# One stage for the queries and the cross attention of a Perceiver-style layer, with half of x in front of the weights

### Which function is being tuned?

```python
x = x + xattn(_layernorm(x), ctx, mask)        # x (2, 512, 512), ctx (2, 8192, 512), mask (512, 8192)

def xattn(query, key, mask):
    q = query @ Wq + bq
    k = key @ Wk + bk
    v = key @ Wv + bv
    scores = where(mask, q @ k.T / sqrt(512), -inf)
    return softmax(scores) @ v
```

### What does the change do?

`queries` is dissolved into `cross_attention`: one program block, no common end between the two. The order and the form of the work in front of the first score change:

- The DMA queue gets bq and bk as eight rows of 128 (before: each broadcast to 128 partitions), the first half of x, Wq, Wk, the second half of x, then all four mask tiles (each has its own buffer), Wv and bv. The context blocks 0 and 1 are issued as soon as the list of live blocks is set.
- VectorE measures the first half of x, and ScalarE normalises it, before they split the weights. The second half is measured between the products of M. ScalarE does the normalisation as an activation; before, VectorE did it.
- Wk bq and Wq bk come from 16 matmuls with two columns of bias as weights (`side`). Before, VectorE computed them as eight row products.
- c comes from 16 matmuls whose weights are the two columns `chl`, read by 512 columns of xnT, and it is turned and read in the first block of keys. Before, it took 64 matmuls whose weights were tiles of xnT.
- Two of the four mask tiles are folded on GpSimd by adds, the others reduced on VectorE.
- x + bv and the split of Wv run on GpSimd after its work for the first block of keys. Before, they ran in `queries`.
- The semaphores of the stage are cleared and handed back together at its end.

```diff
+def reusable_last(nc, sems):
+    numbers = [(sem.name, sem.num) for sem in sems]
+    nc.clear_and_free_semaphores(sems)
+    for name, num in numbers:
+        nc.release_semaphore(nc.alloc_semaphore(name=f"{name}_cleared", num=num))
...
 # sync
+                for i, n in enumerate(("bq", "bk")):
+                    sp.dma_start(brow[i * DC:(i + 1) * DC], io[n].rearrange("(c p) -> c p", p=P)).then_inc(b_in, 16)
+                xs = io["x"].rearrange("b (t p) d -> b p t d", p=P)
+                sp.dma_start(x[:, 0:QT], xs[0]).then_inc(x_in[0], 16)
+                for i, n in enumerate(("Wq", "Wk")):
+                    sp.dma_start(wraw[:, i], io[n].rearrange("(c p) e -> p c e", p=P)).then_inc(w_in[i], 16)
+                sp.dma_start(x[:, QT:NT], xs[1]).then_inc(x_in[1], 16)
+                for t in range(QT):
+                    sp.dma_start(mask_rows[t], io["mask"].rearrange("(t p) k -> t p k", p=P)[t]).then_inc(mask_in[t], 16)
+                sp.dma_start(T["latent"][:, 0:DC], io["Wv"].rearrange("(c p) e -> p c e", p=P)).then_inc(wv_in, 16)
...
+                count = blocks(sp)
                 load(0)
-                count = taken(sp, load)
+                load(1)
...
 # gpsimd
+                for t in (1, 2):
+                    pool.wait_ge(mask_in[t], 16)
+                    words = mask_rows[t].bitcast(I32).rearrange("p (b w) -> p b w", b=NB)
+                    n = KB // 8
+                    while n >= 2:
+                        link(pool.tensor_tensor(words[:, :, 0:n], words[:, :, 0:n], words[:, :, n:2 * n], ALU.add))
+                        n //= 2
+                    pool.tensor_copy(red_pair[:, t - 1], words[:, :, 0:2]).then_inc(red_p, 1)
...
-                count = taken(pool, step)
+                count = blocks(pool)
+                pool.wait_ge(c_ready, 2)
+                step(1)
+                pool.wait_ge(c_read, 1)
+                pool.memset(acc[:, 6:8], 0.0).then_inc(state_set, 1)
+                pool.wait_ge(bv_in, 16)
+                for t in range(NT):
+                    link(pool.tensor_tensor(x[:, t], x[:, t], bv[:], ALU.add))
+                pool.wait_ge(wv_in, 16)
+                pool.tensor_copy(T["Wvhi"][:], T["latent"][:, 0:DC]).then_inc(wv_split, 1)
...
+                taken(pool, count, step)
...
 # tensor (the turns of the weights come first, as before)
+                def side(w):
+                    n = 0
+                    for e in range(DC):
+                        for a in range(2):
+                            ins = pe.matmul(ps[0:2, GB + w], bcol[:, (1 - w) * DC + e], wT[a][w][e], start=n == 0,
+                                            stop=n == 2 * DC - 1)
+                            n += 1
+                    ins.then_inc(side_ready, 1)
...
+                side(0)
+                pe.wait_ge(w_lo, 2 * DC)
+                side(1)
+                product(0)
+                product(1)
...
+                turn_norm(0)
+                turn_norm(1)
+                product(2)
+                turn_norm(2)
+                turn_norm(3)
+                product(3)
+                pe.wait_ge(m_lo, DC)
+                for i in range(2 * DC):
+                    query(i)
+                    if i < DC:
+                        turn_norm(QT + i)
+                    if i == DC - 1:
+                        pe.wait_ge(red_v, 2)
+                        pe.wait_ge(red_p, 2)
...
+                        ins.then_inc(any_ready, 1)
+                pe.wait_ge(chl_ready, 1)
+                for half in range(2):
+                    n = 0
+                    for d in range(DC):
+                        for h in (xnThi, xnTlo):
+                            ins = pe.matmul(ps[0:2, MB + half], chl[:, d], h[:, d, half * 512:half * 512 + 512], start=n == 0,
+                                            stop=n == 2 * DC - 1)
+                            n += 1
+                    ins.then_inc(c_ready, 1)
...
 # scalar
+                deviation(0)
+                for t in range(QT):
+                    normed(t)
+                for i in range(2 * DC):
+                    weights_hi(i)
...
 # vector
+                for t in range(QT):
+                    moments(t)
+                variance(0)
+                scales(0)
+                for i in range(2 * DC):
+                    weights_lo(i)
+                product_lo(0)
+                for t in range(QT, NT):
+                    moments(t)
+                variance(1)
+                product_lo(1)
+                side_columns()
...
+                for i in range(2 * DC):
+                    query_lo(i)
+                    if i < DC:
+                        norm_lo(QT + i)
+                    if i == 1:
+                        seen(3)
+                    if i == DC - 1:
+                        live_blocks()
...
 # program
-                queries(nc, T, io)
-                cross_attention(nc, T, io)
+            cross_attention(nc, T, io)
+            reusable_last(nc, T["front_sems"])
```

More of the change, by code:

```diff
@@ L60, in apart, with cross_attention @@
     eng.sem_inc(waited, 1)
[L63 to L81, removed]
-    with ExitStack() as ctx:
[L83 to L92, removed]
+def cross_attention(nc, T, io):
+    with ExitStack() as ctx:
+        m = Mem(nc, ctx, T["front_sems"])
+        ps, x, ident, acc = T["ps"], T["x"], T["ident"], T["acc"]
+        m_run, l_run = T["m_run"], T["l_run"]
+        xn = acc
+        ghi, glo = m.sb("g_hi", [P, DC, B * S], F32R), m.sb("g_lo", [P, DC, B * S], F32R)
+        wThi, wTlo = ghi, glo
+        live = m.sb("live", [P, NB + 2], I32)
+        with ExitStack() as early:
+            e = Mem(nc, early)
+            mask_a = e.sb("mask_rows_a", [P, 2, KEYS], U8)
+            wraw = e.sb("wraw", [P, 2, DC, D])
+            mask_b = e.sb("mask_rows_b", [P, 2, KEYS], U8)
+            Mhi, Mlo = (e.sb(f"M_{h}", [P, DC, D], F32R) for h in ("hi", "lo"))
+            xnThi, xnTlo = (e.sb(f"xnT_{h}", [P, DC, B * S], F32R) for h in ("hi", "lo"))
+        mask_rows = [mask_a[:, 0], mask_a[:, 1], mask_b[:, 0], mask_b[:, 1]]
+        raw = m.sb("ctx_raw", [P, B, KC, D])
+        cThi, cTlo = m.sb("ctxT_hi", [P, B, DC, KB], F32R), m.sb("ctxT_lo", [P, B, DC, KB], F32R)
+        chi = m.sb("ctx_hi", [P, B, KC, D], F32R)
+        clo = m.sb("ctx_lo", [P, B, KC, D], F32R)
+        bias = m.sb("mask_bias", [P, QT, KB])
+        pThi, pTlo = (m.sb(f"probsT_{h}", [P, 2, KB], F32R) for h in ("hi", "lo"))
+        p = m.sb("probs", [P, 2, KB])
+        mask = m.sb("mask_block", [P, QT, KB], U8)
+        rmax = m.sb("rmax", [P, NT])
+        shift, corr, rsum = (m.sb(n, [P, NT, NB + 1]) for n in ("shift", "corr", "rsum"))
+        sides = p[0:2]
+        crow = acc[0:2, 6:8].rearrange("p t d -> p (t d)")
+        bv, brow = m.sb("bv_rows", [P, D]), m.sb("bias_chunks", [2 * DC, P])
+        bcol, bprod = m.sb("bias_columns", [P, 2 * DC, 2], F32R), m.sb("bias_products", [P, DC])
+        colsum, wgcol, bb = m.sb("colsum", [P, 2, DC]), m.sb("g_bias", [P, DC]), m.sb("bb", [P, 1])
@@ L93, in queries @@
         chl = m.sb("wqbk_halves", [P, DC, 2], F32R)
-        cpair, csum = m.sb("c_pair", [P, NT, 2]), m.sb("c_sum", [P, NT])
+        c = m.sb("c", [P, NT])
         stats, mv = m.sb("stats", [P, NT, 6]), m.sb("mv", [P, NT, 2])
-        varp, std, rstd = (m.sb(n, [P, NT]) for n in ("varp", "std", "rstd"))
+        varp, std, rstd, offset = (m.sb(n, [P, NT]) for n in ("varp", "std", "rstd", "offset"))
         red, act_f = m.sb("red", [P, QT, NB]), m.sb("act_f", [P, NB])
+        red_pair = m.sb("red_pair", [P, 2, NB, 2])
@@ L100, in queries @@
         order, total = m.sb("order", [P, NB]), m.sb("total", [P, 1])
[L102 to L106, removed]
+        b_in, bv_in, wv_in, wv_split = m.sem("b_in"), m.sem("bv_in"), m.sem("wv_in"), m.sem("wv_split")
+        w_in, x_in = [m.sem("wq_in"), m.sem("wk_in")], [m.sem("x_in0"), m.sem("x_in1")]
+        mask_in = [m.sem(f"mask_in{t}") for t in range(QT)]
+        ones_set, iota_set, ident_set = m.sem("ones_set"), m.sem("iota_set"), m.sem("ident_set")
         pool_step, dve_step = m.sem("a_pool_step"), m.sem("a_dve_step")
-        var_ready, std_ready, xn_ready = m.sem("var_ready"), m.sem("std_ready"), m.sem("xn_ready")
+        b_turned, b_split, side_ready, side_copied = m.sem("b_turned"), m.sem("b_split"), m.sem("side_ready"), m.sem("side_copied")
+        side_turned, bias_col, chl_ready = m.sem("side_turned"), m.sem("g_bias_ready"), m.sem("chl_ready")
+        var_ready, std_ready, offset_ready, xn_ready = (m.sem(n) for n in ("var_ready", "std_ready", "offset_ready", "xn_ready"))
         w_turned, w_hi, w_lo = m.sem("w_turned"), m.sem("w_hi"), m.sem("w_lo")
@@ L349, in cross_attention @@
-def cross_attention(nc, T, io):
-    with ExitStack() as ctx:
-        m = Mem(nc, ctx)
-        ps, ident, ghi, glo, live = T["ps"], T["ident"], T["ghi"], T["glo"], T["live"]
-        m_run, l_run, acc, c = T["m_run"], T["l_run"], T["acc"], T["c"]
```

(244 more changed lines are left out.)

272 lines of the change are left out of this document (51 added, 221 removed).

### What does the profiler show before the change?

One profiled execution on the slowest core, in us unless ns is written; L12 is line 12 of the kernel. 1 busy time (PEld: TensorE's weight loads), 2 busy tenths in 40 slices (PEclk: granted clock), 3 DMA queues, 4 the chain that ended last, 5 costly groups with the idle time before them and its releaser, 6 DMA issues. The chain is left out here.

```text
span 980.2 us, 13516 instructions
## 1 busy us (share of the span) xinstructions
PE 883.5 (90%) x4736; PEld 743.3 (76%) x4736; DVE 485.0 (49%) x1032; ACT 242.8 (25%) x512; POOL 276.3 (28%) x230
## 2 busy tenths in 40 slices
PE   3497899999998997699994979999999999989997
PEld 2386788888886855555553769999999999957886
DVE  4973344444444745556542876223223223247777
ACT  2120332233332226256562330000000000042221
POOL 0601632222221100422221222343343525003333
PEclk9797799999999998589996889999999999999999
DMA  8040401111110002544512210212122120000001
GB/s 327 5 140 36 150 9 55 43 53 43 53 43 1 1 0 76 130 99 104 126 35 68 65 34 11 86 43 78 50 63 65 45 84 0 0 1 1 22 22 43
DMA packets 49737, 56.62 MB, mean 58 GB/s; under 512 B 5536, under 2 KB 34080, under 8 KB 49184
## 3 DMA queue, kind: packets, MB, share of 16 engines
q1 hardware_dynamic: 47648, 55.89, 19.1%
q0 software_dynamic: 2048, 0.20, 0.2%
HBM read 41.20 MB, written 2.10 MB: 44 GB/s over the span
## 5 line engine op out<-in xcount | busy, mean ns | idle before, releaser
L1368 DVE SCALAR_TENSOR_TENSOR acc<-ps,w,acc 128x384 f32<-128x384 f32 x128 | 78.7, 618 | 180.7 <-PE ps L1445 180.7
L1095 DVE CUSTOM_DVE_ANT_0 ps<-ps,tri 128x128 f32<-128x128 f32 (+3 forms) x128 | 62.4, 506 | 54.0 <-PE ps L962 53.8
L1445 PE MATMUL ps<-expert_hi,xn3T_hi 128*128 128x384 f32 x256 | 87.4, 341 | 0.0
L1445 PE MATMUL ps<-expert_hi,xn3T_lo 128*128 128x384 f32 x256 | 87.2, 341 | 0.0
L1445 PE MATMUL ps<-expert_lo,xn3T_hi 128*128 128x384 f32 x256 | 87.2, 340 | 0.0
L1445 PE MATMUL ps<-Wv_hi,xn3T_hi 128*128 128x384 f32 x256 | 85.6, 335 | 0.0
L1445 PE MATMUL ps<-Wv_hi,xn3T_lo 128*128 128x384 f32 x256 | 85.6, 334 | 0.0
L1445 PE MATMUL ps<-Wv_lo,xn3T_hi 128*128 128x384 f32 x256 | 85.6, 334 | 0.0
L1659 DVE SCALAR_TENSOR_TENSOR x<-ps,w,x 128x512 f32<-128x512 f32 x96 | 68.3, 749 | 19.6 <-PE ps L1564 19.6
L962 PE MATMUL ps<-k,q 96*128 96x128 f32 (+3 forms) x128 | 54.2, 437 | 17.2 <-DMA k<-kT_hi 10.1
L1574 ACT COPY qkT<-ps 128x512 f32<-128x512 f32 x4 | 2.2, 594 | 261.2 <-PE ps L1515 261.2
(11 more groups left out here) (315 smaller groups left out, 2172.5 us busy)
## 6 DMA issues: line engine op xcount, KB each, us to landing
ctx_raw<-in_ctx_dram SPq DMA_DIRECT2D x10, 1024.0 KB, 5.1
mask_rows<-in_mask_dram SPq DMA_DIRECT2D x4, 1024.0 KB, 9.5
q<-qT_hi SPq DMA_DIRECT2D x32, 128.0 KB, 2.4
k<-kT_hi SPq DMA_DIRECT2D x32, 128.0 KB, 2.7
expert_raw<-in_qp_dram SPq DMA_DIRECT2D x16, 256.0 KB, 2.9
expert_raw<-in_kp_dram SPq DMA_DIRECT2D x16, 256.0 KB, 3.3
expert_raw<-in_vp_dram SPq DMA_DIRECT2D x16, 256.0 KB, 3.8
expert_out_raw<-in_op_dram SPq DMA_DIRECT2D x16, 256.0 KB, 4.3
```

The source lines that it names most:

```text
L1095: dve.tensor_tensor_reduce(out=ps[:, ROW + t % 2, 0:n], in0=ps[:, ROW + t % 2, 0:n], in1=tri[:, S - n:S], scale=1.0, scalar=LOWEST, op0=AL ...
L1368: dve.scalar_tensor_tensor(out=y[:, t], in0=ps[:, (t + 4) % 8, 0:Q3], scalar=w[:, t, bass.ds(r * 2 + (j - 2), 1)], in1=y[:, t], op0=ALU.mu ...
L1445: ins = pe.matmul(ps[:, (t + 4) % 8, 0:Q3], a[:, d, tile(t)], b[j][:, d], start=i == 0, stop=i == 3 * DC - 1)
```

### What were the times without the change?

| what | value |
|---|---|
| device time, median of 3 runs (lowest to highest) | 984.33 us (978.96 to 984.71) |
| profiled execution: its time, its span | 982.08 us, 980.2 us |
| busy TensorE (PE), VectorE (DVE), ScalarE (ACT), GpSimd (POOL) | 883.5, 485.0, 242.8, 276.3 us |
| PE busy in 30 to 40 and 40 to 50 us, with the granted clock as a share of full speed | 2.79 us at 0.76, 3.24 us at 0.50 |
| PE busy in 90 to 100 and 100 to 110 us, with the granted clock | 2.53 us at 0.50, 7.96 us at 0.50 |
| PE busy in 200 to 300 us, with the granted clock | 100.0 us at 1.00 |
| eight turned tiles of x or of weights: PE for two of them, ACT for one, DVE for one | 1.94, 0.59, 0.69 us |
| one of the eight g products: start to start | 2.72 us |
| landing of a 1 MB context load after its issue, median | 5.3 us |

### What was expected?

TensorE is busy without a gap from 200 us, so only the road to the first score can move: 22 us earlier plus about 2 us of clock, 984 - 24 + 1, about 961; predicted 960 us, range 951 to 969.

### What happened to the run time?

Change in run time: -3.0%.

The kernel now takes 952.75 us (median of 4 runs, 950.2 to 954.68) where it took 982.97 us (4 runs, 978.96 to 984.71). The ratio is 0.9697, with a 95% interval of 0.9657 to 0.9736. The profiled execution took 950.2 us, and its span is 948.3 us. The profiled execution is the fastest of the four.

A forecast was written before the change was run, and what follows sets the result against it.

The forecast's parts named there:

- this hole: Before the first score: VectorE's row product lasts 9.26 us beside GpSimd's bv add; TensorE idles 13.97 us, returning at half clock.
- both causes: Before the first score: context issued near 68, landed by 74, hiding a 7.47 us wait; c in 16 matmuls, about 4 us.
- the road to the first score: TensorE's work up to the first score: M from about 30, g to 73.5, c to 77.5, score near 83 instead of 105.34.
- its sum of 961: Whole kernel: 984 - 24 + 1, about 961 us.
- x in front of the weights: Kernel start: x loads first, weights split only from about 15 us, M begins at about 30 instead of 24.27.
- The clock at the boundary: Between the two program blocks: TensorE waits 7.47 us for the context and turns it at half clock.
- the 2 us that were booked for first scores at full clock: At the first scores: about 2 us more gain because they no longer run at half clock.
- The way to slower: In the attention: GpSimd's folds, bv and Wv (some 10 and 17 us) hold VectorE up; about 988 us; slower 0.02.
- The 1 us allowed for clearing the semaphores and for the folded mask tiles: Clearing semaphores and small waits on folded mask tiles: perhaps 1 us given back.

### Why the prediction held, and where its steps missed

- **The main cause.** The kernel went from 982.97 to 952.75 us. Half of that was a wait of TensorE for VectorE: VectorE's row products, each with two SBUF inputs, stood still while GpSimd's instructions ran (9.26 us beside an add of 9.27 us; 0.69 us without it). In the kernel before, delaying GpSimd's add and its split of Wv until the four row products were done brought it from 982.25 to 966.34 us with nothing else changed. The prediction named this hole, and its stall of 13.97 us plus the half clock behind it, rightly.
- **The other half.** It is the context load, hidden behind g and c, and c as 16 matmuls of 512 columns: with both undone the changed kernel took 966.2 us, against 951.98 us as it is. With the context load alone held back it took 960.34 us, and with c alone as 64 matmuls again 957.83 us. The prediction had both causes. The two halves, measured in different kernels, are 15.9 and 14.2 of the 30.2 us.
- **The step that missed: the road to the first score.** The prediction walked it to 83 us and the trace shows 77.25 us, or 78.15 in a second profile of the changed kernel. It let the products of M start near 30 us; they started at 27.05. It had put the end of the weights' turns at 24.5 us, and the 16 side matmuls, which follow them, began at 22.50, before the last low halves of the weights were done (24.19). For the side matmuls it allowed 5.5 us; they took 4.55 in one profile and 5.50 in the other, so that part is chance. From there to g it allowed 17 us and the trace shows 15.2, and for g and its turns 26.5 against 25.9. The context was issued at 62.14 us, not 68. These surpluses are 5.75 of the 8 us by which its sum of 961 was too high. Another 1 us is the time it started from (984, where four runs have 982.97), and what is left lies within the spread of the runs (950.2 to 954.68).
- **Idle time of TensorE behind the cross attention.** The prediction took TensorE to be busy without a gap from 200 us on, and the text ahead of it put most of the idle time into the first 110 us. Of the 96.7 us in which TensorE is idle in the profile before, 41.4 lie in the first 110 us and 54.6 behind 314 us. The forecast does not suffer, as the change leaves that part alone: 53.4 us are idle there after.
- **x in front of the weights.** The prediction booked it as a cost of nearly 6 us at the start of M. With the weights put first again the side matmuls did start 5.9 us earlier, but the time was 950.25 us, no measurable difference: x's norm then came on TensorE's path between the products, and the first score was 1.9 us earlier. The early cost was there, and so was a later saving that the prediction left out.
- **The clock at the boundary.** The prediction told TensorE's half clock there together with the wait for the context. With c in its earlier form and the context already landed, the clock fell to 0.51 within the 64 matmuls, at 72 us, with no wait at all. In the kernel before it also fell there, at 86 us. And the 2 us that were booked for first scores at full clock are not certain: one profile of the changed kernel shows them at full clock, another at half.
- **The way to slower.** The prediction feared that GpSimd's mask folds, and its bv and Wv work inside the attention, would hold VectorE up and TensorE with it. That did not come. GpSimd is busy 9.60 and 9.45 us of the stretches 80 to 90 and 90 to 100 us with the moved work, and TensorE is busy 10.0 us in both:

```profile
80.00:90.00 10.00, 10.00 (x62) 8.46 (x61) 5.78 (x14) 3.62 (x10) 9.60 (x7) 1.00 0.43 133
90.00:100.00 10.00, 10.00 (x47) 8.12 (x46) 4.87 (x9) 3.74 (x10) 9.45 (x8) 1.00 0.30 105
```

(Windows of the kernel after: stretch, length, busy us and instructions of PE, PEld, DVE, ACT, POOL; granted clock, DMA share, GB/s.) Most of VectorE's operations there read PSUM and one SBUF tile, the kind that GpSimd's add left alone when it was delayed in the kernel before. One instruction seems to have been held, the last step of c:

```profile
83.71 4.61 POOL L267 TENSOR_TENSOR ctx_lo<-ctx_raw,ctx_hi 128x2048 fp32r<-128x2048 f32 x1
...
87.18 1.17 DVE L755 TENSOR_SCALAR c<-c,bb 128x8 f32<-128x8 f32 x1
```

It ended with GpSimd's instruction (88.35 against 88.32 us); in the second profile, where it ran after that one, it took 0.23 us. TensorE did not wait for it. The 1 us allowed for clearing the semaphores and for the folded mask tiles did not show either: TensorE waited for no mask tile, and the kernel behind the cross attention took 663.5 us, and 665.2 in the second profile, against 666.2 before.

### What carries over to other kernels?

Look in the timeline for VectorE instructions of one shape with very different lengths, and lay GpSimd's beside them: where they end together, moving GpSimd's work by one wait is worth trying before any rebuild, and here that alone gave half of the gain. Issue the first load of the next stage as soon as its address is known, and undo a reordering by itself before crediting it with the gain: here the order that the change is named after made no difference that the runs resolve.

### What did the runs show of the hardware that was not expected?

TensorE's granted clock fell from full (2.4 GHz) to half (1.2 GHz) while the records show it busy 2.00 of 2.00 us. The windows of the kernel before, in the columns above:

```profile
84.00:86.00 2.00, 2.00 (x20) 2.00 (x20) 1.79 (x7) 0.00 (x0) 0.00 (x0) 1.00 0.00 0
86.00:88.00 2.00, 2.00 (x13) 2.00 (x13) 1.15 (x5) 0.00 (x0) 0.00 (x0) 0.60 0.00 0
88.00:90.00 2.00, 2.00 (x11) 2.00 (x10) 0.00 (x0) 0.00 (x0) 0.00 (x0) 0.50 0.00 0
```

What ran was the chain of 64 matmuls that read two columns each; it happened wherever this chain was in a kernel (at 86 us before, at 70 with GpSimd's add delayed, at 72 both times when it was put back). In both profiles of the changed kernel the 16 matmuls of 512 columns that replace it ran at full clock to their end. The ends of matmuls in the records are modelled, so a busy share of 1 says that there was no gap and not how much the array did; why this chain brings the clock down is not shown.
